# Packed code arrays and a second load queue in an eight-core transformer layer

### Which function is being tuned?

```python
def _dequant(codes, scales):
    w = codes.astype(jnp.float32) - 8.0
    return w * jnp.repeat(scales, 128, axis=0)

x = hidden_states
n = layernorm(x)
q, k, v = n @ _dequant(q_codes, q_scales), n @ _dequant(k_codes, k_scales), n @ _dequant(v_codes, v_scales)
q, k = rope(q), rope(k)
attn = softmax(q @ k.T * 128 ** -0.5 + causal_mask)
x = x + (attn @ v) @ _dequant(o_codes, o_scales)
n = layernorm(x)
h = silu(n @ W_gate.T) * (n @ W_up.T)
out = x + h @ W_down.T
```

### Which lines change?

The codes of k, q and v of a group stand in one array, 12 KB for each partition, and one DMA loads a group. It is issued by ACT, as are the loads of the o codes and of the three FFN weights, at fixed places of ACT's program. SP keeps the loads of the start (among them the k, q and v codes of group 0 and the k codes of group 1, taken out of the packed array), the v scales, the swaps and the store. The gate weights lie in the packed buffers. The waits of the readers are on one semaphore for a whole group of codes; those of group 0 and of the first k stay apart.

```diff
 CODES = 3
+CW = KT * P
+ROW = (2 + HPG) * CW
...
-        k_codes = ring("k_codes", CODES, [P, KT, P], I32)
-        v_codes = ring("v_codes", CODES, [P, KT * P], I32)
-        q_codes = sb("q_codes", [P, CODES, HPG, KT, P], I32)
+        codes = sb("codes", [P, CODES, ROW], I32)
+        k_codes = [tiles3(codes[:, n, 0:CW]) for n in range(CODES)]
+        q_codes = [codes[:, n, CW:ROW - CW].rearrange("p (h k d) -> p h k d", h=HPG, k=KT) for n in range(CODES)]
+        v_codes = [codes[:, n, ROW - CW:] for n in range(CODES)]
...
             def _(sp):
-                def load_k(g):
...
-                    sp.dma_start(k_codes[n][:], kc[g]).then_inc(d_k[n], 16)
-                def load_v(g):
+                def load_v_scale(g):
                     n = g % CODES
                     if g >= CODES:
                         sp.wait_ge(wv_prod, g - CODES + 1)
-                    sp.dma_start(v_codes[n][:], vc[g]).then_inc(d_v[n], 16)
-                    sp.dma_start(v_scale[n][:], vs[g].partition_broadcast(P)).then_inc(d_v[n], 16)
-                def load_q(g, j):
...
-                    sp.dma_start(q_codes[:, n, pair], qc[g][:, pair]).then_inc(d_q[n][j], 16)
-                def load_o(g):
...
-                    sp.dma_start(o_codes[n][:], oc[g]).then_inc(d_o[n], 16)
-                def load_down(part):
-                    for c in DOWN_LOADS[part]:
-                        sp.dma_start(down_16[:, c], wd[:, c]).then_inc(d_down, 16)
+                    sp.dma_start(v_scale[n][:], vs[g].partition_broadcast(P)).then_inc(d_v_scale[n], 16)
...
                 sp.dma_start(ident[:], eye).then_inc(d_id, 16)
+                sp.dma_start(k_codes[0], tiles3(cc[0][:, 0:CW])).then_inc(d_first_k[0], 16)
+                for j in range(PAIRS):
+                    pair = slice((1 + 2 * j) * CW, (3 + 2 * j) * CW)
+                    sp.dma_start(codes[:, 0, pair], cc[0][:, pair]).then_inc(d_first_q[j], 16)
+                sp.dma_start(unit_scale[:], us).then_inc(d_us, 16)
                 sp.dma_start(v_scale_all[:], vs_all).then_inc(d_vs, 16)
-                sp.dma_start(unit_scale[:], us).then_inc(d_us, 16)
-                load_k(0)
-                load_q(0, 0)
-                load_q(0, 1)
-                load_v(0)
                 sp.dma_start(rope_q_sb[:], rope_q).then_inc(d_tab_q, 16)
                 for n, table in enumerate((cos_sb, sin_sb)):
                     sp.dma_start(table[:, 0:SEQ], rope_k[n]).then_inc(d_tab, 16)
-                load_k(1)
+                sp.dma_start(v_codes[0], cc[0][:, ROW - CW:]).then_inc(d_first_v, 16)
+                load_v_scale(0)
+                sp.dma_start(k_codes[1], tiles3(cc[1][:, 0:CW])).then_inc(d_first_k[1], 16)
                 sp.dma_start(out_scale[:], os_).then_inc(d_os, 16)
-                load_q(1, 0)
-                load_q(1, 1)
-                load_k(2)
                 sp.dma_start(mask[:], causal).then_inc(d_mask, 16)
+                load_v_scale(1)
...
-                for i in range(GROUPS):
-                    swap_halves(i, 0)
-                    if active(i + 1):
-                        load_v(i + 1)
-                    if i and active(i + 2):
-                        load_k(i + 2)
-                    if i > 1 and active(i + 2):
-                        load_q(i + 2, 0)
-                    if i == LAST:
-                        load_o(LAST - 1)
-                    if i == LAST - 1:
-                        load_down(0)
-                    swap_halves(i, 1)
-                    if i <= 1:
-                        load_q(i + 2, 0)
-                    if active(i + 2):
-                        load_q(i + 2, 1)
-                    if 0 < i < LAST:
-                        load_o(i - 1)
-                load_o(LAST)
-                load_down(1)
                 sp.wait_ge(ln_row, TILES)
                 sp.dma_start(x_res, x_own).then_inc(d_own, 16)
-                sp.wait_ge(q_cast, of_pair(GROUPS - 1, PAIRS - 1))
-                sp.dma_start(gate_16, wg).then_inc(d_gate, 16)
-                sp.dma_start(up_16[:], wu).then_inc(d_up, 16)
+                for i in range(GROUPS):
+                    swap_halves(i, 0)
+                    swap_halves(i, 1)
+                    if active(i + 2):
+                        load_v_scale(i + 2)
...
             def _(act):
+                def load_codes(g):
+                    n, first = g % CODES, CW if g == 1 else 0
+                    if g >= CODES:
+                        act.wait_ge(k_cast, g - CODES + 1)
+                        act.wait_ge(q_cast, of_pair(g - CODES, PAIRS - 1))
+                        act.wait_ge(wv_prod, g - CODES + 1)
+                    act.dma_start(codes[:, n, first:], cc[g][:, first:]).then_inc(d_codes[n], 16)
+                def load_o(g):
...
+                    act.dma_start(o_codes[n][:], oc[g]).then_inc(d_o[n], 16)
+                def load_down():
+                    act.dma_start(down_16[:], wd).then_inc(d_down, 16)
+                def load_up():
+                    act.dma_start(up_16[:], wu).then_inc(d_up, 16)
+                def load_gate():
+                    act.wait_ge(k_cast, GROUPS)
+                    act.wait_ge(q_cast, of_pair(GROUPS - 2, PAIRS - 1))
+                    act.wait_ge(wv_prod, GROUPS - 1)
+                    act.dma_start(gate_16, wg).then_inc(d_gate, 16)
...
                 for t in range(TILES):
                     normed_hi(t)
+                load_codes(1)
...
                 first_k(0)
+                load_codes(2)
                 for i in range(GROUPS):
...
                     first_q(g, 2)
                     first_q(g, 3)
+                    if i < RING:
+                        load_o(i)
+                    elif i > RING:
+                        load_o(i - 1)
+                    if active(i + CODES):
+                        load_codes(i + CODES)
+                    elif i == LAST - 2:
+                        load_down()
+                    elif i == LAST - 1:
+                        load_up()
+                    elif i == LAST:
+                        load_gate()
...
                     if i == LAST:
                         cast_o(s, 1)
+                        load_o(LAST)
...
+        "cc": np.concatenate([
+            halves(a["k_codes"]).reshape(KT, P, NKV, 1, P).transpose(2, 1, 3, 0, 4),
+            halves(a["q_codes"]).reshape(KT, P, NKV, HPG, P).transpose(2, 1, 3, 0, 4),
+            a["v_codes"].reshape(KT, P, NKV, 1, P).transpose(2, 1, 3, 0, 4),
+        ], 2).reshape(NKV, P, ROW),
```

More of the change, by code:

```diff
@@ L55 @@
 HALF = HID // 2
-DOWN_LOADS = [[slice(2 * c, 2 * c + 2) for c in part] for part in (range(4), range(4, 7))]
 DOWN_LAG = 1
@@ L78, in f, with layer_kernel @@
     return ap.bitcast(F32)
-def layer_kernel(nc, x, x_own, kc, vc, vs, qc, us, oc, os_, vs_all, wg, wu, wd, rope_k, rope_q, causal, eye, out):
+def layer_kernel(nc, x, x_own, cc, vs, us, oc, os_, vs_all, wg, wu, wd, rope_k, rope_q, causal, eye, out):
     with ExitStack() as whole:
@@ L158, in layer_kernel @@
         out_scaled = [tiles3(x_all[:, 1, :]), sb("out_scaled1", [P, KT, OWN], F32)]
-        gate_16 = q_codes[:].rearrange("p r h k d -> p (r h k d)").bitcast(F16)[:, 0:MT * KT * P].rearrange(
+        gate_16 = codes[:].rearrange("p r c -> p (r c)").bitcast(F16)[:, 0:MT * KT * P].rearrange(
             "p (m k c) -> p m k c", m=MT, k=KT)
@@ L182, in layer_kernel @@
         d_tab, d_tab_q, tab_q = sem("d_tab"), sem("d_tab_q"), sem("tab_q")
-        d_k, d_v = ([sem(f"d_{n}{i}") for i in range(CODES)] for n in "kv")
-        d_q = [[sem(f"d_q{i}_{j}") for j in range(PAIRS)] for i in range(CODES)]
+        d_codes = [sem(f"d_codes{i}") for i in range(CODES)]
+        d_first_k = [sem(f"d_first_k{g}") for g in range(2)]
+        d_first_q = [sem(f"d_first_q{j}") for j in range(PAIRS)]
+        d_first_v = sem("d_first_v")
+        d_v_scale = [sem(f"d_v_scale{i}") for i in range(CODES)]
         d_o = [sem(f"d_o{i}") for i in range(RING)]
@@ L213, in loaded, with loaded_codes @@
             return 16 * dmas * (g // slots + 1)
+        def loaded_codes(g):
+            return 16 * (g // CODES + (g % CODES > 0))
         def of_unit(g, u):
@@ L274, in _ @@
             def _(sp):
-                def load_k(g):
-                    n = g % CODES
-                    if g >= CODES:
-                        sp.wait_ge(k_cast, g - CODES + 1)
-                    sp.dma_start(k_codes[n][:], kc[g]).then_inc(d_k[n], 16)
-                def load_v(g):
+                def load_v_scale(g):
                     n = g % CODES
@@ L285, in load_v @@
                         sp.wait_ge(wv_prod, g - CODES + 1)
-                    sp.dma_start(v_codes[n][:], vc[g]).then_inc(d_v[n], 16)
-                    sp.dma_start(v_scale[n][:], vs[g].partition_broadcast(P)).then_inc(d_v[n], 16)
-                def load_q(g, j):
-                    n, pair = g % CODES, slice(2 * j, 2 * j + 2)
-                    if g >= CODES:
```

(83 more changed lines are left out.)

### Where does the old version spend its time?

The page is one execution under the profiler, slowest core; times in us unless marked ns, Lnnn a source line. Parts: engine busy times, 40 slices in busy tenths (PEclk is TensorE's granted clock), DMA queues, the critical chain, the costliest instruction groups (busy, mean ns, idle before and its releaser), DMA issues.

```text
span 160.8 us, 3597 instructions; the slowest of 8 cores (151.1 to 160.8 us)
## 1 busy us (share of the span) xinstructions
PE 130.0 (81%) x1208; PEld 111.9 (70%) x1208; DVE 108.8 (68%) x363; ACT 95.5 (59%) x238; POOL 88.9 (55%) x112
## 2 busy tenths in 40 slices
PE   6768873799994994998894598894979995999992
PEld 5447763486794893888784588883936874999991
DVE  0755767578649579789884998996576987233232
ACT  3463561268891778589767699668098932222230
POOL 3015507996284639976584998498956997000000
PEclk9975998589998799599999999999699999699998
DMA  4889999979999999999999969998999900000001
GB/s 137 134 233 359 281 247 300 256 153 319 244 138 276 298 289 233 289 175 208 346 248 274 316 148 201 338 285 210 319 328 324 403 25 4 0 0 6 0 4 65
DMA packets 12658, 33.82 MB, mean 210 GB/s; under 512 B 1760, under 2 KB 3936, under 8 KB 11360
## 3 DMA queue, kind: packets, MB, share of 16 engines
q1 hardware_dynamic: 12640, 33.59, 76.9%
HBM read 30.18 MB, written 0.26 MB: 189 GB/s over the span
## 4 chain that ended last, share of the span: by engine, by line
DMA 35%; PE 26%; DVE 15%; POOL 8%; issue 6%; SPq 6%; ACT 3%; DVEq 0%; POOLq 0%
DMA swapped<-raw 13%; PE ps_u L1124 9%; DMA v_scale<-vs 8%; DMA o_codes<-oc 8%; DMA q_codes<-qc 5%; DVE raw L669 5%; PE ps_u L1016 3%; POOL swapped L819 3%; POOL roped L822 3%; PE ps_pv L1152 2%; PE ps_u L931 2%; PE ps_s L1152 2%; DVE prob L697 2%; DVE raw L658 2%; SPq L312 2%
## 5 line engine op out<-in xcount | busy, mean ns | idle before, releaser
L669 DVE SCALAR_TENSOR_TENSOR raw<-ps_u,unit_scale,raw 128x128 f32<-128x128 f32 x96 | 26.7, 340 | 8.2 <-ACT raw L416 7.9
L819 POOL TENSOR_TENSOR swapped<-swapped,sin_sb 128x512 f32<-128x512 f32 (+1 forms) x16 | 16.0, 998 | 21.4 <-DMA swapped<-raw 21.4
L1016 PE MATMUL ps_u<-heads_hi,wo 128*128 128x128 f16 x124 | 18.4, 236 | 6.2 <-ACT v_sb L371 5.5
L610 DVE SCALAR_TENSOR_TENSOR out_t<-ps_u,out_scale_m,out_t 128x128 f32<-128x128 f32 x84 | 23.0, 341 | 0.4 <-PE ps_u L1016 0.4
L931 PE MATMUL ps_u<-xn_hi,wq 128*128 128x128 f16 x128 | 18.1, 231 | 2.5 <-DVE raw L669 1.9
L814 POOL TENSOR_TENSOR roped<-raw,cos_sb 128x512 f32<-128x512 f32 (+1 forms) x16 | 17.8, 1112 | 1.6 <-DVE raw L669 1.2
L1016 PEld LDWEIGHTS ps_u<-heads_hi,wo 128*128 128x128 f16 x124 | 13.3, 108 | 7.6 <-issue 6.7
L1016 PE MATMUL ps_u<-heads_lo,wo 128*128 128x128 f16 x124 | 18.2, 235 | 0.0
L931 PE MATMUL ps_u<-xn_lo,wq 128*128 128x128 f16 x128 | 18.1, 231 | 0.0
L390 ACT ACTIVATE wq<-q_codes 128x1024 f16<-128x1024 int32 x14 | 14.8, 1061 | 4.9 <-DMA q_codes<-qc 4.9
L822 POOL TENSOR_TENSOR roped<-roped,swapped 128x512 f32<-128x512 f32 (+1 forms) x16 | 16.1, 1007 | 2.3
(11 more groups left out here) (132 smaller groups left out, 316.1 us busy)
## 6 DMA issues: line engine op xcount, KB each, us to landing
q_codes<-qc SPq DMA_DIRECT2D x16, 512.0 KB, 9.0
o_codes<-oc SPq DMA_DIRECT2D x8, 1024.0 KB, 11.3
k_codes<-kc SPq DMA_DIRECT2D x8, 256.0 KB, 7.3
v_codes<-vc SPq DMA_DIRECT2D x8, 256.0 KB, 5.3
v_scale<-vs SPq DMA_DIRECT2D x8, 256.0 KB, 7.1
swapped<-raw SPq DMA_DIRECT2D x16, 128.0 KB, 5.2
down<-wd SPq DMA_DIRECT2D x7, 256.0 KB, 7.0
q_codes<-wg SPq DMA_DIRECT2D x1, 1792.0 KB, 13.0
```

Source lines behind the costliest of these rows:

```text
L610: dve.scalar_tensor_tensor(out=out_t[:, c, :], in0=out_bank(g, h)[:, kcols(c)], scalar=out_scale_m[:, c, HPG * g + h:HPG * g + h + 1], in1 ...
L669: dve.scalar_tensor_tensor(out=row, in0=halves_of(ps_u[Q_BANK[h]][:, kcols(k)]), scalar=unit_scale[:, g, 1 + h, k:k + 1], in1=row, op0=ALU ...
L819: pool.tensor_tensor(swapped[n][:, c], swapped[n][:, c], sin_sb[:, c], ALU.mult).then_inc(r_sin, 1)
L1016: mm = pe.matmul(halves_of(out_bank(g, h)[:, kcols(c)]), wo[n][:, h, kcols(c)], part[n][:, h // 2, :, h % 2, :], start=part is heads_hi, s ...
```

### How long did it take before?

| | before |
|---|---|
| time, median of 3 runs | 162.45 us |
| the runs | 161.29, 163.02, 162.45 us |
| span of the profiled execution, slowest core (no time of its own is listed for it) | 160.8 us |
| spans of the 8 cores in it | 151.1 to 160.8 us |
| mean granted TensorE clock, die 0 / die 1 | 0.932 / 0.943 |
| busy: PE, DVE, ACT, POOL | 130.0, 108.8, 95.5, 88.9 us |
| moved by DMA on that core | 33.82 MB, mean 210 GB/s |
| DMA packets: all / under 2 KB / under 8 KB | 12658 / 3936 / 11360 |

### What was expected?

It took the attention passes, up to about 128 us, as bound by transfers and their order in one queue, no engine being full. A 9 us gain less 1.5 us for ACT's issues gave net about 7.5 us, to 155.0 us (148.0 to 162.0).

### Faster or slower?

Slower: a run takes 12.2% more time than it did.

| | before | after |
|---|---|---|
| time, median | 162.25 us (161.29 to 163.02, 4 runs) | 181.12 us (180.83 to 183.58, 4 runs) |
| ratio, 95% interval | | 1.122 [1.114, 1.130] |
| the profiled execution: time / span of the slowest core | - / 160.8 us | 180.83 / 179.0 us |
| busy: PE, DVE, ACT, POOL | 130.0, 108.8, 95.5, 88.9 us | 129.2, 108.0, 95.8, 88.1 us |
| DMA: moved / packets | 33.82 MB / 12658 | 33.82 MB / 8914 |

In some executions of every kernel here the cores of one die show a lower clock and the time is some per cent longer: in the tables of the experiments a bracket behind a time holds the executions without this, and the profiled ones of the last three kernels (181.28, 172.95 and 175.73 us) are executions with it.

What follows compares the result with a forecast made beforehand.

Steps and rivals of the forecast that it cites:

- A swap no longer stands behind code loads in its queue: Attention passes: with code loads off its queue, a swap should come from its median of 5.4 us towards 2.9 us.
- v scales and o codes are asked for earlier: Attention passes: earlier requests for these loads, which with swaps made up most of the chain's 56 us of DMA waits.
- 16% of the passes, 18 us, is not covered by the busiest engine; half of it is won: From 17 to 128 us: better transfers can give at most 18 us; half, 9 us, was taken as gain.
- 18 issues on ACT, 10.5 us, cost 1.5: Attention passes: 18 added issues take ACT an estimated 10.5 us, of which 1.5 us is charged to the path.
- The other side: Exchanges: swap packets wait for large ones, 8 us each time, ACT loses 10 us; about 166 us; slower by over 1%: 0.13.

Runs made afterwards that it cites:

- the last three kernels: Against the changed kernel: ACT silent during the start, 177.54 us; the same with gate weights on SP, 172.95 us; 2 KB pieces at start only, gate on SP, 175.50 us.

### Why was the prediction wrong?

**The main cause of the outcome: the second queue.** Nearly all loads of codes and weights went to ACT's queue, in packets of 8 to 14 KB, and ran up to three groups ahead; the exchanges of halves for the rotation (swap_halves), the loads of the start and the v scales stayed on SP's queue, by then in packets of at most 2 KB. While both had work, the 16 DMA engines took about as many packets of one as of the other (306 and 311 in 10 us on the slowest core), so SP's queue moved 35 GB/s there beside ACT's 291. On that core the first exchange took 25.8 us, where none took over 8.8 us on the slowest core before; in the mean of the cores the first scores slipped by 13.1 us, the stretch from the scores of the seventh group to the FFN (the drain) grew by 4.2 us, and the kernel went from 162.25 to 181.12 us. With the packing kept and all loads issued by SP again, in about the order of the kernel before, it took 164.54 us, a ratio of 1.021 [0.9985, 1.0438].

**"A swap no longer stands behind code loads in its queue", and comes toward 2.9 us: this step failed.** The prediction read the exchange's wait before as a place in a queue, and took a queue of its own as free passage: its sum, 162.5 less 9 plus 1.5 us, has no term for what the exchanges lose by sharing the engines. They shared them all the same, and the median rose from 5.4 to 8.3 us. The row that should have warned was in hand: the DMA engines counted busy throughout. With the codes on ACT's queue cut to pieces of 2 KB, in the same queue and order, 10.4 of the 13.1 us at the start came back, and between 17 and 27 us SP's queue moved 102 GB/s in the mean of the cores in place of 61. So it is the size of the neighbour's packets that made the share so small, at the start at least.

**"v scales and o codes are asked for earlier": half right.** O codes landed in 7.1 us at the median instead of 11.3, and left the chain. V scales, left on SP's queue, took 11.4 instead of 7.1 us.

**"16% of the passes, 18 us, is not covered by the busiest engine; half of it is won": this did not come.** From first to last scores both kernels took 75.1 us. The large rows alone gained nothing that could be measured: on one queue they took 77.1 us for this stretch and 164.54 us in all. Whether the early loads gained something that the exchanges of about 10 us gave back is not shown.

**"18 issues on ACT, 10.5 us, cost 1.5": too high, and not the point.** They took 6.5 to 9.3 us by core; ACT's busy time stayed at 95.8 us, and they hold 0% of the changed kernel's chain.

**The other side was named, and mis-sized.** The prediction's strongest objection was this mechanism, each packet of an exchange waiting for one of 12 KB, priced at 8 us an exchange and 166 us in all. It left out that the exchange also waits for every SP packet ahead of it: at the start these were the output scales, the mask, v scales and rows of x. Moving those four behind the exchange brought the kernel only to 177.19 us, because the wait went to other items of the same queue, the v scales and the output scales; so it is the queue's rate that counts. It left out the end, too: the gate weights issued just ahead of the last exchange. In a kernel where ACT issued no load before the end of the first pass, moving them to SP behind that exchange took the drain from 33.6 to 28.0 us and the time from 177.54 to 172.95 us.

**What stays open.** Whenever the loss at the start was mended alone, by keeping ACT silent there (177.54 us) or by 2 KB pieces for the first loads only (175.50 us, with the gate moved as well), most of it was lost again in the next passes, 83.7 to 84.9 us from the first scores to those of the seventh group in place of 75.1. With all codes in 2 KB pieces that stretch took 79.0 us, which speaks for the packet size. But how much is packet size and how much ACT's running ahead was not separated; no kernel was run with ACT's large loads held back to the pace of use. Nor is it shown why an exchange issued on an empty queue waits before its first packet, as told below.

### What carries over to other kernels?

A second queue is a second claim on the same DMA engines, not more of them: before moving bulk loads to one, compare packet sizes and ask what the small, urgent transfers of the other will get while it has a backlog. With one queue no exchange took over 10.2 us on any core before, or over 12.5 with the packed rows; with a second queue of large packets one took 25.8. So bulk loads on a second queue should come in packets no larger than those of their urgent neighbours, at the price of issues that can hold the engine (6.93 us here), or be issued no earlier than they are needed, which was not tried. The busy share of the DMA engines hides all this; packets and bytes by queue, over the stretch of the stall, show it.

### What did the runs show of the hardware?

**Turns go by packets.** While the first exchange waited (17 to 27 us, slowest core), the two queues sent 306 and 311 packets in 83% and 14% of the engines' time. In the kernel where ACT issued nothing at the start, the stall at 30 to 40 us showed 271 and 266, in 77% and 13%. With 2 KB pieces on ACT's side the counts on one core were 899 and 771. They are equal only while both queues have work: on core 5, where ACT's queue sent 8 packets from 22.5 to 23.5 us, the ten microseconds show 249 and 726. The Trainium skill, DMA: Bandwidth & Descriptors, section Issuing engines are not separate DMA queues, says that starting DMAs from several engines saves only the time to issue them. Here it did not even leave the rest as it was: 181.12 us against 164.54 us with the same packed loads on one queue.

**An exchange can wait for a whole DMA of the other queue before its first packet.** In the changed kernel one was issued at 94.89 and 95.39 us, with nothing of SP's outstanding; between 95 and 99 us only ACT's queue sent packets, nearly all those of 8 KB o codes, and SP's first came with ACT's next DMA (queues from 95 to 99 us, then from 99 to 104):

```profile
q10 hardware_dynamic: 147, 1.17, 100.1%
```

```profile
q10 hardware_dynamic: 132, 1.68, 85.4%
q1 hardware_dynamic: 146, 0.14, 8.1%
```

From 121 to 125 us it was the same, 160 packets of ACT's queue and none of SP's, after an issue at 121.5 us. The first packet came about 4 us after the issue; after an issue at 56.98 us, with both queues empty, it came after 1.1 us. So about 3 of the 10 us of such an exchange are this wait, and most of the rest is turns with 14 KB packets. Its cause was not tested.

**An issue behind a backlog of small pieces holds its engine.** With the codes of a group as 128 rows an issue on ACT took 0.33 us at the median. With them as 768 pieces of 2 KB the median was 0.44 us on the slowest core, so the number of its own pieces costs little; but the one issued behind three loads not yet landed held ACT 6.93 us. Where only those three loads were in 2 KB pieces, the next issue, though of 128 rows of 12 KB, held ACT 6.39 us on the slowest core of that kernel:

```profile
20.48 6.39 ACTq L352 DMA_DIRECT2D codes<-cc  x1
```
